# Two graph attention layers: zero matmuls ahead of the first loads, and new orders for the first and last steps

## The chip, the core and the metric

The kernel runs on one core of a Trainium2 chip. The metric is the device time of one execution in microseconds. Names of engines: PE is TensorE, ACT is ScalarE, DVE is VectorE, POOL is GpSimd, SP is SyncE, which issues all transfers.

## The reference

There are 64 graphs with 128 nodes and 256 features, and an adjacency matrix for each. Two layers follow each other, both in fp32 with 8 heads of 32 features:

```python
# layer 0
q, k, v = x @ Wq + bq, x @ Wk + bk, x @ Wv + bv          # split into heads
attn = softmax(where(adj == 0, -inf, q @ k^T / sqrt(32)))
y = (attn @ v) @ Wo + bo + x
x = (y - mean) * rsqrt(var + 1e-5) * gamma + beta
# layer 1
q, k, v = x @ Wq.T + bq, x @ Wk.T + bk, x @ Wv.T + bv
pros = softmax(where(adj == 0, -16384, q @ k^T))
z = v
for _ in range(4):
    z = 0.9 * (pros @ z) + 0.1 * v
y = x + z
x = (y - mean) / sqrt(var + 1e-5) * gamma + beta
```

## The kernel before

Two graphs make a pair, and the 32 pairs pass through a pipeline. Each engine has its own program, a list of calls such as `queries(l, c, p)`: layer, half, pair. The lists of all engines are written out by hand. In each there is a `begin()` for the first steps, `step(t)` for the body that is repeated (from t = 7 to 29), and `end()` for the last ones. A call begins with its waits on semaphores and ends with an increment. As an engine works through its list in order, a call that waits holds all that stands behind it on that engine.

What the calls do, for a pair:

- PE: `queries`, `keys`, `values` are projections. Their operands are split into a high and a low part in fp32r (`xh`, `xl`, `w_hi`, `w_lo`), three products in six matmuls of 256 columns (lines 361 and 370). `scores` (410) is 32 small matmuls. `turn_probs` (423) transposes probabilities, `attend` and `hop` (433) multiply them with values, `output` (370) is the projection with Wo, `turn_x1` (458) and `turn_hop` (478) transpose. `fold_row` and `fold_columns` (509, 520) work constants out of plain fp32 weights once. `last_hop` and `last_turn` (493, 501) do the last pair's four hops by single graphs.
- ACT: `exp_two` does two heads' exponentials, with their sums (1182). `round_w` makes `w_hi`, `split_hi` makes `xh`, `save_x1h` that of layer 1; `save_pT`, `save_v`, `save_oh`, `save_hop` copy from PSUM.
- DVE: `split_w` makes `w_lo` (1589, 1593), `split_lo` and `save_x1l` make `xl`; `save_q` (1629, 1627) and `save_k` (1639) copy queries and keys with their bias; `mask_scores` (1650) adds the mask and finds maxima; `reciprocals` (1659), `save_ol`, `save_y`, `statistics`, `aggregate`, `add_eps`, `normalise` (1733), `add_hop`, `save_fold`; for the end `last_add` (1796), `last_statistics`, `last_scale`, `finish` (1742, 1747) and `last_shift` (1820).
- POOL: `probabilities` (2249) multiplies exponentials by the reciprocals, `inverse_root` (2262), and the terms of the residual and of the output.
- SP: loads and stores. The opening's order is the input of pair 0, weights 0 and 1, the columns, adjacency 0, weight 2, the identity, the input of pair 1, weight 3, adjacency 1, `x` of pair 0, the rows, weights 4 to 6.

Banks of PSUM are shared: queries and values of layer 0 of a pair go to the same one (`ps_q[0]` and `ps_v[0]`), so `values` waits for `save_q`. The opening of PE and of DVE, before `begin()`'s later steps:

```python
# PE                                    # DVE
queries(0, 1, Pair(0))                  split_hi(P0); split_lo(P0); split_w(0)
queries(0, 0, Pair(0))                  # bq0s <- col
keys(0, 0, Pair(0))                     split_w(1)
keys(0, 1, Pair(0))                     split_w(2)
free((q_s[0], Pair(0)))                 # spread_col <- col
values(0, 1, Pair(0))                   save_q(0, Pair(0))
values(0, 0, Pair(0))                   save_k(0, Pair(0))
scores(0, Pair(0))                      make_mask(Pair(0))
```

Of the kernel before, what the change touches and what calls it, by code (L numbers as in the profile page):

```python
# [79 lines left out]
def two_layers(nc, x, x_t, adj, w, rows, cols, ident_d, out):  # L80
    ctx = ExitStack()
    with ctx:
# [21 lines left out]
        NW = 7  # L104
        w_raw = [sb(f"w_raw{i}", [128, C, D]) for i in range(4, NW)]
# [13 lines left out]
        mhalf = sb("mhalf", [128, 2])  # L119

# [60 lines left out]
        ps_fold_bo, ps_fold = F[1], F[3]  # L181
# [60 lines left out]
        mh_s = sem("mhalf_done")  # L242
        fold_r = sem("folds_ready")
# [20 lines left out]
        LAST_EXP = ((2, 4), (2, 4))  # L264
# [77 lines left out]
        def _(pe):  # L342
# [180 lines left out]

            def begin():
                queries(0, 1, Pair(0))
                queries(0, 0, Pair(0))
                keys(0, 0, Pair(0))
                keys(0, 1, Pair(0))
# [15 lines left out]
                pe.wait_ge(fold_s, 3)  # L544
                turn_probs(0, 0, 1, Pair(0))
                free((mx[0][1][1], Pair(0)))
                scores(0, Pair(1))
                free((pT_s[0][0][1], Pair(0)))
                turn_probs(0, 0, 0, Pair(0))
                pe.wait_ge(fold_s, 1)  # L550
                turn_probs(0, 1, 1, Pair(0))
                free((k_s[0], Pair(1)))
                turn_probs(0, 1, 0, Pair(0))
# [4 lines left out]
                keys(0, 0, Pair(2))  # L558
                free((ol_s, Pair(0)))
                output(1, Pair(0))  # L560
                output(0, Pair(0))
                free((v_s[0], Pair(1)))
                queries(0, 0, Pair(2))
                queries(0, 1, Pair(2))
                keys(0, 1, Pair(2))
                free((q_s[0], Pair(2)))
                values(0, 1, Pair(2))
                free((y_s, Pair(0)))
                turn_x1(Pair(0))
                values(0, 0, Pair(2))  # L570
                free((pT_s[0][0][0], Pair(0)))
                queries(1, 1, Pair(0))
                free((x1l_s, Pair(0)))
                keys(1, 1, Pair(0))
                keys(1, 0, Pair(0))
                queries(1, 0, Pair(0))
                free((k_s[0], Pair(2)))
                turn_probs(0, 1, 0, Pair(1))
                free((k_s[1], Pair(0)))
                turn_probs(0, 1, 1, Pair(1))  # L580
                free((mx[0][1][1], Pair(1)))
                scores(1, Pair(0))
                free((q_s[1], Pair(0)))
                turn_probs(0, 0, 1, Pair(1))
                free((pT_s[0][1][0], Pair(1)))
                values(1, 0, Pair(0))
                free((pT_s[0][0][1], Pair(1)))
                turn_probs(0, 0, 0, Pair(1))
                values(1, 1, Pair(0))
                free((pT_s[0][1][1], Pair(1)))  # L590
                attend(Pair(1))
                free((mx[1][1][0], Pair(0)))
                scores(0, Pair(2))
                free((ol_s, Pair(1)))
                output(1, Pair(1))
                output(0, Pair(1))
# [3 lines left out]
                free((v_s[0], Pair(2)))  # L600
                queries(0, 0, Pair(3))
                queries(0, 1, Pair(3))
# [3 lines left out]
                values(0, 0, Pair(3))  # L606
                free((pT_s[0][0][0], Pair(1)))
                turn_probs(0, 0, 1, Pair(2))
                free((x1l_s, Pair(1)))
                keys(1, 1, Pair(1))  # L610
# [3 lines left out]
                keys(1, 0, Pair(1))  # L614
                free((q_s[1], Pair(1)))
                turn_probs(0, 0, 0, Pair(2))
# [3 lines left out]
                turn_probs(0, 1, 0, Pair(2))  # L620
                free((k_s[1], Pair(1)))
                turn_probs(0, 1, 1, Pair(2))
                values(0, 1, Pair(3))
# [4 lines left out]
                free((pT_s[0][1][0], Pair(2)))  # L628
                values(1, 1, Pair(1))
                free((mx[1][0][0], Pair(1)))  # L630
                scores(0, Pair(3))
                free((ol_s, Pair(2)))
# [3 lines left out]
                turn_probs(1, 0, 0, Pair(0))  # L636
                values(1, 0, Pair(1))
# [4 lines left out]
                free((pT_s[1][0][0], Pair(0)))  # L642
                queries(0, 1, Pair(4))
                queries(0, 0, Pair(4))
                free((v_s[1], Pair(1)))
                keys(0, 0, Pair(4))
                keys(0, 1, Pair(4))
                free((q_s[0], Pair(4)))
                hop(0, Pair(0))
# [3 lines left out]
                values(0, 1, Pair(4))  # L653
                free((k_s[0], Pair(4)))
                turn_hop(0, Pair(0))
                free((pT_s[1][1][1], Pair(0)))
                queries(1, 1, Pair(2))
                queries(1, 0, Pair(2))
                free((x1l_s, Pair(2)))
                keys(1, 1, Pair(2))  # L660
                keys(1, 0, Pair(2))
                free((q_s[1], Pair(2)))
                turn_probs(0, 0, 1, Pair(3))
                values(0, 0, Pair(4))
                free((mx[0][1][0], Pair(3)))
# [3 lines left out]
                free((k_s[1], Pair(2)))  # L669
                turn_probs(0, 1, 1, Pair(3))  # L670
                free((z_s[0], Pair(0)))
                turn_probs(0, 1, 0, Pair(3))
                free((pT_s[0][0][0], Pair(3)))
                hop(1, Pair(0))
                free((pT_s[0][1][1], Pair(3)))
                attend(Pair(3))
                free((pT_s[0][1][0], Pair(3)))
                values(1, 1, Pair(2))
                free((mx[1][1][1], Pair(2)))
                scores(0, Pair(4))  # L680
                free((hT_s[1], Pair(0)))
                turn_probs(1, 0, 1, Pair(1))
                free((ol_s, Pair(3)))
                output(0, Pair(3))
                free((v_s[0], Pair(4)))
                turn_hop(1, Pair(0))
                values(1, 0, Pair(2))
                output(1, Pair(3))
# [3 lines left out]
                hop(2, Pair(0))  # L692
                free((pT_s[1][0][1], Pair(1)))
                turn_probs(1, 1, 1, Pair(1))
                free((y_s, Pair(3)))
                turn_probs(1, 1, 0, Pair(1))
# [6 lines left out]
                turn_x1(Pair(3))  # L703
                free((q_s[0], Pair(5)))
                hop(0, Pair(1))
                keys(0, 1, Pair(5))
                free((pT_s[1][1][1], Pair(1)))
                queries(1, 0, Pair(3))
                free((hT_s[0], Pair(1)))
                turn_hop(2, Pair(0))  # L710
                free((x1l_s, Pair(3)))
                keys(1, 1, Pair(3))
                queries(1, 1, Pair(3))
                keys(1, 0, Pair(3))
                free((k_s[0], Pair(5)))
                turn_hop(0, Pair(1))
                free((q_s[1], Pair(3)))
                turn_probs(0, 0, 1, Pair(4))

# [63 lines left out]
            def end():  # L783
# [5 lines left out]
                turn_probs(0, 0, 0, Pair(27))  # L789
                free((z_s[0], Pair(24)))  # L790
                turn_probs(0, 1, 0, Pair(27))
                values(0, 0, Pair(28))
                free((k_s[1], Pair(26)))
                turn_probs(0, 1, 1, Pair(27))
# [8 lines left out]
                free((v_s[0], Pair(28)))  # L803
                turn_hop(1, Pair(24))
                free((hT_s[1], Pair(24)))
                turn_probs(1, 0, 1, Pair(25))
                free((ol_s, Pair(27)))
                output(0, Pair(27))
                output(1, Pair(27))
                free((z_s[1], Pair(24)))  # L810
                queries(0, 0, Pair(29))
                queries(0, 1, Pair(29))
# [1695 lines left out]
```

## Time and profile before

| | |
|---|---|
| median of 3 runs | 775.83 us (775.48 to 776.38) |
| the profiled execution | 775.56 us |
| its span, first to last instruction | 773.7 us |
| PE, ACT, DVE, POOL busy | 97%, 86%, 82%, 71% |

An engine is busy while one of its instructions runs. PE's matmuls are pipelined, so that starts, not durations, tell their rate. The granted clock is the share of PE's full clock that the throttle let through by the records. A wait names the instruction that released the waiting one.

### The profile page before, as it was taken

To read this page: it belongs to the slowest core of one execution; us is meant where nothing else is said; L and a number is where in the kernel's file an instruction comes from. 1 tells how busy PE (TensorE), PEld (TensorE's weight loads), DVE (VectorE), ACT (ScalarE), POOL (GpSimd) and SP (SyncE) were. 2 spreads that over 40 slices of the span, in tenths; PEclk is the share of its full clock that TensorE was granted. 3 is DMA by queue.
4 is the path that set the end of the run, shared out by engine and by line. 5 is a ranking of instruction groups with operands and counts; after the bars stand their busy time and mean duration, and the time that the engine had idled before them with its cause. 6 is when DMAs were issued, how large, how long until landed. Compare 5 with 4: busy or idle time off the path is not lost.

```text
span 773.7 us, 32608 instructions
## 1 busy us (share of the span) xinstructions
PE 751.8 (97%) x11544; PEld 705.6 (91%) x11544; DVE 637.0 (82%) x3101; ACT 667.5 (86%) x2575; POOL 547.7 (71%) x418
## 2 busy tenths in 40 slices
PE   7889999999999999999999999999999999999995
PEld 6778999999999999999999999999999999998883
DVE  5778778888888888888888888888888888899787
ACT  4788999889889889889988989988988988998782
POOL 0435767666777877777777777877777786678886
PEclk9999999999999999999999999999999999999998
DMA  7101011010111101111110111110111110010012
GB/s 242 49 25 48 23 41 31 24 29 23 51 50 50 50 19 33 51 50 51 50 30 24 50 51 50 50 40 28 36 50 51 50 49 32 10 30 3 30 44 69
DMA packets 33247, 34.14 MB, mean 44 GB/s; under 512 B 2368, under 2 KB 28864, under 8 KB 33088
## 3 DMA queue, kind: packets, MB, share of 16 engines
q1 hardware_dynamic: 33088, 32.06, 13.9%
q8 instruction: 95, 1.56, 0.9%
q14 instruction: 64, 0.52, 0.2%
HBM read 23.67 MB, written 8.39 MB: 41 GB/s over the span
## 4 chain that ended last, share of the span: by engine, by line
PE 92%; issue 3%; ACT 2%; POOL 1%; DVE 1%; DMA 0%; DVEq 0%; SPq 0%; POOLq 0%; ACTq 0%
PE psF L361 23%; PE psF L433 18%; PE psF L370 17%; PE psF L423 15%; PE psS L410 9%; PE psF L478 7%; PE psF L458 2%; ACT ex L1182 1%; PE psS L493 1%; POOL pr L2249 1%; DMA pT<-in_w 0%; ACT pT L1193 0%; POOL rstd L2262 0%; PE psF L509 0%; PE psS L501 0%
## 5 line engine op out<-in xcount | busy, mean ns | idle before, releaser
L1182 ACT ACTIVATE ex<-sm,nmax 128x128 f32<-128x128 f32 x1024 | 397.8, 396 | 2.6 <-DVE nmax L1650 2.4
L2249 POOL TENSOR_TENSOR pr<-ex,rec 128x1024 f32<-128x1024 f32 x126 | 241.1, 1914 | 126.0 <-DVE rec L1659 122.5
L1650 DVE CUSTOM_DVE_ANT_0 sm<-psS,mask 128x128 f32<-128x128 f32 x1024 | 228.2, 284 | 42.2 <-PE psS L410 42.1
L1182 ACT ACTIVATION_READ_ACCUMULATOR ex<-sm,nmax 128x1 f32 x1024 | 200.3, 196 | 0.0
L1193 ACT ACTIVATE pT<-psF 128x512 f32<-128x512 f32 x256 | 139.3, 597 | 37.9 <-PE psF L423 37.6
L423 PE MATMUL psF<-ident,pr 128*128 128x128 f32 x1024 | 138.6, 276 | 1.1 <-DVE b_col L1836 0.4
L423 PEld LDWEIGHTS psF<-ident,pr 128*128 128x128 f32 x1024 | 112.5, 141 | 10.9 <-ACT pT L1193 1.3
L361 PE MATMUL psF<-xh,w_hi 128*128 128x256 f32 x512 | 111.9, 300 | 8.8 <-DVE w_lo L1589 5.5
L361 PE MATMUL psF<-xh,w_lo 128*128 128x256 f32 x512 | 103.1, 283 | 0.0
L361 PE MATMUL psF<-xl,w_hi 128*128 128x256 f32 x512 | 102.6, 282 | 0.0
L433 PE MATMUL psF<-pT,z 128*32 128x128 f32 x2976 | 98.4, 274 | 0.4 <-DVE z L1764 0.4
L361 PEld LDWEIGHTS psF<-xh,w_hi 128*128 128x128 f32 x512 | 79.0, 191 | 15.2 <-issue 13.1
L433 PEld LDWEIGHTS psF<-pT,z 128*32 128x32 f32 x2976 | 80.2, 110 | 5.7 <-issue 1.8
L1650 DVE DVE_READ_ACCUMULATOR2_ANT nmax<- 128x1 f32 x1024 | 84.9, 83 | 0.0
L361 PEld LDWEIGHTS psF<-xh,w_lo 128*128 128x128 f32 x512 | 79.5, 191 | 0.0
L361 PEld LDWEIGHTS psF<-xl,w_hi 128*128 128x128 f32 x512 | 79.3, 190 | 0.0
L2270 POOL TENSOR_TENSOR xb<-x_in,bo_row 128x512 f32<-128x512 f32 x32 | 41.7, 1302 | 47.6 <-DVE y L1689 47.6
L410 PE MATMUL psS<-kT,qT 32*128 32x128 f32 x2048 | 75.1, 283 | 0.1
L478 PE MATMUL psF<-ident,hT 128*128 128x128 f32 x496 | 73.5, 273 | 1.0 <-ACT hT L1216 0.9
L410 PEld LDWEIGHTS psS<-kT,qT 32*128 32x128 f32 x2048 | 63.0, 186 | 10.8 <-issue 6.4
L2262 POOL TENSOR_TENSOR rstd<-ve,mhalf 128x2 f32<-128x2 f32 x63 | 47.0, 746 | 36.0 <-DVE ve L1721 35.4
L478 PEld LDWEIGHTS psF<-ident,hT 128*128 128x128 f32 x496 | 57.0, 140 | 2.2 <-ACT hT L1216 1.5
(94 smaller groups left out, 1440.5 us busy)
## 6 DMA issues: line engine op xcount, KB each, us to landing
xt_in<-in_x_t SPq DMA_DIRECT2D x32, 256.0 KB, 3.3
x_in<-in_x SPq DMA_DIRECT2D x32, 256.0 KB, 3.0
out<-o_t SPq DMA_DIRECT2D x30, 256.0 KB, 2.2
adj_in<-in_adj SPq DMA_DIRECT2D x32, 128.0 KB, 2.3
pT<-in_w SPq DMA_DIRECT2D x4, 256.0 KB, 3.9
row<-in_rows SPq DMA_DIRECT2D x1, 768.0 KB, 7.5
w_raw<-in_w SPq DMA_DIRECT2D x3, 256.0 KB, 7.7
out<-o_t SPq DMA_DIRECT2D x4, 128.0 KB, 1.8
```

What stands on the lines that cost most here:

```text
L361: last = nc.tensor.matmul(dst[:, c * T:(c + 1) * T], w_p[e][:, i, kc, c * 128:(c + 1) * 128], x_p[a][:, kc, :], start=(n == 0 and kc == 0) ...
L370: last = nc.tensor.matmul(dst[:, b * D:(b + 1) * D], x_p[a](kc), w_p[e][:, i, kc, :], start=(n == 0 and kc == 0), stop=(n == 2 and kc == C ...
L410: last = nc.tensor.matmul(psS[:, o:o + N], qT[l][r, c, b * N:(b + 1) * N], kT[l][r, c, b * N:(b + 1) * N], start=True, stop=True)
L423: last = nc.tensor.transpose(ps_T[l][b][c][:, g * N:(g + 1) * N], pr[l][:, b, G * c + g, :], ident[:, :])
L433: last = nc.tensor.matmul(dst[32 * g:32 * g + 32, o:o + N], src[:, b, h * HD:(h + 1) * HD], p_T[:, b, h, :], start=True, stop=True)
L478: last = nc.tensor.transpose(ps_u[j][:, o:o + 128], hT[p.parity][:, b * C + c, :], ident[:, :])
L1182: e = nc.scalar.activation(ex[l][:, b, h, :], sm[l][:, b, h, :], ACT.Exp, scale=-1.0, bias=nmax[l][:, b, h:h + 1], accum_out=tot[l][:, b, ...
L1193: nc.scalar.activation(pT[l][p.parity][:, b, G * c:G * c + G, :], ps_T[l][b][c][:, :].rearrange("p (g n) -> p g n", g=G), ACT.Copy).then_i ...
L1650: last = nc.vector.tensor_tensor_reduce(sm[l][:, b, h, :], psS[:, o:o + N], mask[p.parity][:, b, :], -1.0, BIG, ALU.add, ALU.min, nmax[l][ ...
L2249: nc.gpsimd.tensor_tensor(pr[l][:, b, :, :], ex[l][:, b, :, :], rec[l][:, b, :].unsqueeze(2).broadcast_to([128, H, N]), ALU.mult).then_inc ...
L2262: nc.gpsimd.tensor_tensor(rstd[l][:, :], ve[l][:, :], mhalf[:, :], ALU.pow).then_inc(rstd_s[l].sem, 1)
L2270: nc.gpsimd.tensor_tensor(xb[:, :, :], x_in[p.parity][:, :, :], both(bo_row[:, :, :]), ALU.add).then_inc(xb_s.sem, 1)
```

## The change

DVE clears a tile `zeros` of 128x256 as its first instruction. PE waits for that alone and multiplies the tile by itself five times, into the bank of `ps_fold`, ahead of `begin()`; nothing reads the result. All lists of `begin()` and `end()` are reordered, on PE, ACT, DVE and POOL. Step 7 is written out at the end of `begin()`, and the loop runs from 8 to 29. `LAST_EXP`, the count of exponentials that `last_reciprocals` waits for, follows ACT's new order. The list of SP, the bodies of `step(t)` and all helpers stay.

```diff
+        WARM = 5
+        zeros = sb("zeros", [128, 256])
-        LAST_EXP = ((2, 4), (2, 4))
+        LAST_EXP = ((4, 2), (3, 4))
...
+            def keep_warm(times):
+                for _ in range(times):
+                    nc.tensor.matmul(ps_fold[:, :256], zeros[:, :128], zeros[:, :256], start=True, stop=True)
+            pe.wait_ge(zeros_s, 1)
+            keep_warm(WARM)
...
             def begin():                        # PE
                 queries(0, 1, Pair(0))
                 queries(0, 0, Pair(0))
+                keys(0, 1, Pair(0))
                 keys(0, 0, Pair(0))
-                keys(0, 1, Pair(0))
                 free((q_s[0], Pair(0)))
...
                 fold_row(0, 3, ps_fold_bo)
+                free((v_s[0], Pair(0)))
+                queries(0, 1, Pair(1))
                 free((k_s[0], Pair(0)))
+                keys(0, 0, Pair(1))
+                queries(0, 0, Pair(1))
                 keys(0, 1, Pair(1))
-                free((v_s[0], Pair(0)))
-                queries(0, 0, Pair(1))
                 fold_row(1, 6, ps_fold)
-                queries(0, 1, Pair(1))
                 fold_columns()
-                keys(0, 0, Pair(1))
...
                 save_oh(Pair(1))                # ACT
                 exp_two(1, 0, 0, 0, Pair(0), masked=True)
+                save_v(1, Pair(0))
                 save_v(0, Pair(2))
...
+            nc.vector.memset(zeros[:, :], 0.0).then_inc(zeros_s, 1)    # DVE
             split_hi(P0)
...
-                normalise(0, 1, Pair(0))
                 normalise(0, 0, Pair(0))
+                normalise(0, 1, Pair(0))
+                reciprocals(0, 0, Pair(1))
                 split_w(5)
+                save_k(0, Pair(2))
                 save_x1l(Pair(0))
                 reciprocals(0, 1, Pair(1))
                 split_w(6)
-                reciprocals(0, 0, Pair(1))
-                save_k(0, Pair(2))
-                save_k(1, Pair(0))
                 save_q(1, Pair(0))
+                save_k(1, Pair(0))
...
+                normalise(0, 1, Pair(1))
                 reciprocals(0, 0, Pair(2))
-                normalise(0, 1, Pair(1))
+                normalise(0, 0, Pair(1))
...
                 last_add(3, 0)                  # DVE, end
+                last_add(3, 1)
                 last_statistics(0)
+                last_statistics(1)
                 last_aggregate(0)
+                last_aggregate(1)
+                last_scale(0)
+                last_eps(1)
                 last_eps(0)
+                last_scale(1)
                 finish(0, Pair(30))
+                last_shift(1)
                 last_shift(0)
...
             def begin():                        # POOL
+                add_bias(Pair(0))
                 probabilities(0, 0, Pair(0))
                 probabilities(0, 1, Pair(0))
-                add_bias(Pair(0))
...
+                last_hop(0, 1)                  # PE, end
+                last_hop(0, 0)
...
             begin()
-            run(step, 7, 30)
+            run(step, 8, 30)
             end()
```

## Rows read from the trace of the kernel before

**Rows 1.** The page, part 1: busy time, share of the span, instructions.

```profile
PE 751.8 (97%) x11544; PEld 705.6 (91%) x11544; DVE 637.0 (82%) x3101; ACT 667.5 (86%) x2575; POOL 547.7 (71%) x418
```

**Rows 2.** Busy time by stretch: its length, engines, PE clock, DMA.

```profile
5.00:10.00 5.00, 4.48 (x21) 4.51 (x22) 2.86 (x6) 1.26 (x2) 0.00 (x0) 1.00 0.99 302
...
200.00:600.00 400.00, 400.00 (x6228) 381.45 (x6224) 335.00 (x1674) 357.91 (x1395) 299.27 (x226) 1.00 0.15 43
...
760.00:774.00 14.00, 5.87 (x96) 3.33 (x95) 9.50 (x29) 2.49 (x6) 6.96 (x8) 0.78 0.28 95
```

**Rows 3.** Sum of stretches from 5.5 to 90 us, and PE's longest later wait.

```profile
sum 84.50, PE 78.23; mean PE 7.82
...
PE psF L361 <- ACT v L1165: 1.6, 1, 1.6
```

**Rows 4.** Timeline of the first 14 us: start, us, engine, line, operation.

```profile
0.72 0.10 POOL L2241 MEMSET mhalf<- 128x2 f32 x1 [0.29 <-POOLq L2501]
...
3.22 0.43 DVE L1602 CAST xh<-xt_in 128x512 fp32r<-128x512 f32 x1 [3.22 <-DMA xt_in<-in_x_t]
...
5.52 0.77 PE L361 MATMUL psF<-xh,w_hi 128*128 128x256 f32 x2 [5.52 <-DVE w_lo L1589]
...
6.51 0.63 PE L361 MATMUL psF<-xl,w_hi 128*128 128x256 f32 x2
...
7.96 0.69 DVE L1589 TENSOR_TENSOR w_lo<-pT,w_hi 128x512 fp32r<-128x512 f32 x1 [1.31 <-ACT w_hi L1150]
...
8.90 0.68 DVE L1629 SCALAR_TENSOR_TENSOR qT<-psF,bq0s 128x512 f32<-128x512 f32 x1
...
9.50 0.63 PE L361 MATMUL psF<-xh,w_hi 128*128 128x256 f32 x2
...
10.53 0.40 PE L370 MATMUL psF<-w_hi,xh 128*128 128x256 f32 x2
...
11.73 0.40 PE L370 MATMUL psF<-w_hi,xl 128*128 128x256 f32 x2
...
12.06 1.17 PE L410 MATMUL psS<-kT,qT 32*128 32x128 f32 x32
...
13.17 1.13 PE L509 MATMUL psF<-pT,spread_col 128*128 128x256 f32 x4
```

**Rows 5.** Timeline of DVE and POOL near 36 us; durations of line L1593.

```profile
36.07 2.47 DVE L1593 SCALAR_TENSOR_TENSOR w_lo<-w_raw,col,w_hi 128x256 fp32r<-128x256 f32 x2
...
36.23 2.03 POOL L2249 TENSOR_TENSOR pr<-ex,rec 128x1024 f32<-128x1024 f32 x1 [3.50 <-DVE rec L1659]
...
L1593 DVE SCALAR_TENSOR_TENSOR w_lo<-w_raw,col,w_hi x6: 435/474/2122, 27.8 to 36.4; 128x256 fp32r<-128x256 f32 x6
```

**Rows 6.** Timeline of PE, 15 to 80 us; in brackets the idle time before.

```profile
25.46 1.08 PE L433 MATMUL psF<-pT,v 128*32 128x128 f32 x32 [0.26 <-ACT pT L1193]
...
28.06 0.48 PE L370 MATMUL psF<-w_hi,oh 128*128 128x256 f32 x2 [0.33 <-ACT w_hi L1153]
...
36.08 0.47 PE L361 MATMUL psF<-xh,w_hi 128*128 128x256 f32 x2 [1.14 <-ACT xh L1208]
...
40.51 1.17 PE L410 MATMUL psS<-kT,qT 32*128 32x128 f32 x32
...
50.28 0.50 PE L361 MATMUL psF<-xh,w_hi 128*128 128x256 f32 x2 [1.55 <-ACT v L1165]
...
55.30 0.63 PE L423 MATMUL psF<-ident,pr 128*128 128x128 f32 x4 [0.18 <-POOL pr L2249]
```

**Rows 7.** Timeline of ACT: ten exponentials, from the first to what follows.

```profile
28.36 0.40 ACT L1182 ACTIVATE ex<-sm,nmax 128x128 f32<-128x128 f32 x1
...
32.22 0.91 ACT L1153 ACTIVATE w_hi<-w_raw,col 128x256 fp32r<-128x256 f32 x2
```

**Rows 8.** Timeline of the end: the last add and the last write.

```profile
766.90 0.41 DVE L1796 TENSOR_TENSOR y<-psS,zf 128x256 f32<-128x256 f32 x1
...
770.43 0.48 DVE L1820 SCALAR_TENSOR_TENSOR o_t<-o_t,last_rstd,row 128x256 f32<-128x256 f32 x1
```

More of the change, by code:

```diff
@@ L613, in begin @@
                 queries(1, 0, Pair(1))
-                keys(1, 0, Pair(1))
-                free((q_s[1], Pair(1)))
-                turn_probs(0, 0, 0, Pair(2))
+                values(0, 0, Pair(3))
                 free((mx[0][1][1], Pair(2)))
@@ L635, in begin @@
                 free((v_s[0], Pair(3)))
-                turn_probs(1, 0, 0, Pair(0))
-                values(1, 0, Pair(1))
+                queries(0, 0, Pair(4))
+                queries(0, 1, Pair(4))
                 free((y_s, Pair(2)))
@@ new lines, in begin @@
+                free((pT_s[0][0][1], Pair(4)))
+                turn_probs(0, 0, 0, Pair(4))
+                free((z_s[0], Pair(1)))
+                turn_probs(0, 1, 0, Pair(4))
+                free((k_s[1], Pair(3)))
+                turn_probs(0, 1, 1, Pair(4))
+                values(0, 1, Pair(5))
+                free((pT_s[0][0][0], Pair(4)))
+                hop(1, Pair(1))
+                free((pT_s[0][1][1], Pair(4)))
+                attend(Pair(4))
+                free((pT_s[0][1][0], Pair(4)))
@@ new lines, in begin @@
+                hop(3, Pair(0))
+                free((mx[1][1][1], Pair(3)))
+                scores(0, Pair(5))
+                free((hT_s[1], Pair(1)))
+                turn_probs(1, 0, 1, Pair(2))
+                free((v_s[0], Pair(5)))
+                turn_hop(1, Pair(1))
+                free((ol_s, Pair(4)))
+                output(0, Pair(4))
+                output(1, Pair(4))
+                free((z_s[1], Pair(1)))
+                queries(0, 0, Pair(6))
+                free((hT_s[3], Pair(0)))
@@ new lines, in begin @@
+                values(1, 0, Pair(3))
+                queries(0, 1, Pair(6))
+                values(1, 1, Pair(3))
+                free((y_s, Pair(4)))
+                turn_probs(1, 1, 0, Pair(2))
+                free((pT_s[1][0][1], Pair(2)))
+                turn_probs(1, 1, 1, Pair(2))
+                free((q_s[0], Pair(6)))
+                turn_probs(1, 0, 0, Pair(2))
+                free((v_s[1], Pair(3)))
+                keys(0, 0, Pair(6))
+                keys(0, 1, Pair(6))
+                free((pT_s[1][1][1], Pair(2)))
@@ new lines, in begin @@
+                turn_hop(3, Pair(0))
+                free((pT_s[1][1][0], Pair(2)))
+                turn_x1(Pair(4))
+                free((pT_s[1][0][0], Pair(2)))
+                hop(0, Pair(2))
+                free((k_s[0], Pair(6)))
+                hop(2, Pair(1))
+                free((z_s[3], Pair(0)))
+                queries(1, 0, Pair(4))
+                queries(1, 1, Pair(4))
+                free((x1l_s, Pair(4)))
+                keys(1, 0, Pair(4))
+                free((hT_s[0], Pair(2)))
@@ L720, in step @@
+                turn_hop(2, Pair(1))
+                keys(1, 1, Pair(4))
+                free((hT_s[2], Pair(1)))
+                turn_hop(0, Pair(2))
+                free((q_s[1], Pair(4)))
+                turn_probs(0, 0, 1, Pair(5))
             def step(t):
@@ L990, in end @@
                 turn_hop(3, Pair(26))
+                free((z_s[2], Pair(26)))
+                values(0, 0, Pair(31))
+                values(0, 1, Pair(31))
+                free((z_s[3], Pair(26)))
+                turn_probs(1, 0, 1, Pair(28))
                 free((hT_s[3], Pair(26)))
@@ L1036, in end @@
                 free((ol_s, Pair(31)))
+                output(1, Pair(31))
                 output(0, Pair(31))
@@ L1579, in _ @@
             begin()
-            run(step, 7, 30)
+            run(step, 8, 30)
             end()
@@ new lines, in end @@
+                statistics(1, Pair(25))
+                reciprocals(1, 0, Pair(28))
+                save_q(1, Pair(29))
+                add_eps(1, Pair(24))
+                reciprocals(0, 1, Pair(30))
+                save_k(1, Pair(29))
+                add_hop(2, Pair(26))
+                add_hop(0, Pair(27))
+                mask_scores(1, 0, 0, Pair(29))
+                reciprocals(1, 1, Pair(28))
+                mask_scores(1, 0, 1, Pair(29))
+                mask_scores(1, 1, 1, Pair(29))
```

1162 lines of the change are left out of this document (609 added, 553 removed).

## The prediction

> **What bounds the kernel now.** I read the page first: TensorE (PE) is busy for 751.8 of 773.7 us, ScalarE (ACT) 86%, VectorE (DVE) 82%, GpSimd (POOL) 71% [rows 1]. Then busy time by stretch, which tells where PE's missing 22 us lie. From 200 to 600 us PE is busy for 400.0 of 400.0 [rows 2]: the loop of steps has no hole, and the change leaves the body of `step` as it is, so nothing is won or lost there. The holes are at the two ends. PE starts at 5.52 us; between 5.5 and 90 us it is idle for 84.50 - 78.23 = 6.3 us, the longest wait being 1.6 us for `save_v` on ACT [rows 3]. At the end it is busy for 5.87 of the last 14 us [rows 2]. As each part of the loop waits for PE, a microsecond that PE is ahead at 60 us is a microsecond at the end, unless the last steps spend it.
>
> There is a loss that "busy" hides. The timeline of the first matmuls [rows 4] has 14 matmuls of 256 columns between 6.51 and 9.50 us, 214 ns each, and 10 of them between 10.53 and 11.73 us, 120 ns each. The granted clock reads 1.00 over the first of these [rows 2], so that column does not show this; 256 columns in 214 ns is what 1.2 GHz gives, and 2.4 GHz would give half. The change of rate comes at about 10.0 us, some 4.5 us after PE's first matmul at 5.52. 21 matmuls before it at 214 instead of 120 ns cost 2.0 us.
>
> **The change part by part.**
> *The zero tile.* DVE clears 128x256 (0.43 us at most, what its cast of 128x512 takes) while it has nothing else: it waits for the first load until 3.22 us. GpSimd sets its own constant at 0.72 us [rows 4], so PE can begin near 1.1 us. `zeros` is plain fp32 and each such matmul is two records in the trace (`fold_row`, two matmuls, shows x4 in 1.1 us, 0.27 us a record, at the high rate [rows 4]). Ten records cost 2.7 us at that rate and, scaled by 214/120, 4.8 us at the low one; doubled, 5.4 us. The zeros end between 3.8 and 6.5 us, likeliest near 5.9 with the rate changing near 5.6 (1.1 + 4.5). So the first query matmul is late by 0.4 us, at most 1.0, and runs at the high rate.
>
> *What the rate is worth.* `queries` and `keys` of pair 0, 24 matmuls, then take 2.9 us, from 5.9 to 8.8 us, not to 10.5. But `values` writes the bank that `save_q` reads, and DVE does `save_q` only at 8.90 to 9.58, since it stands behind the third weight's split at 7.96, which waits for that weight's rounding [rows 4]. So `values` starts at 9.65 and not at 10.53: 0.9 us of the 2.0 is handed on, and about 0.9 us is now a wait. That wait is also why 0.4 us, even 0.8 us, of late zeros costs nothing: their cover is this wait. If the rate does not rise, the 0.9 falls to 0; if the wait were not there, it would be 2.0 less 0.4.
>
> The Trainium skill (TensorE: Matmul & The Clock Gate, Part 1: The HAM clock gate) says that PE starts at 1.2 GHz until it has been kept busy, that the onset varies from run to run, and that a fit to one count of cold matmuls is unsafe. By the trace alone the gain is 0.9; by a late onset in the changed kernel the first queries would still be slow, and since only a delay beyond 9.65 us counts, the sum would hardly move.
>
> *The orders of the opening.* I walked the new lists against the durations of the old trace. Scores of pair 0 end near 12.3 instead of 13.2 [rows 4], ACT's 16 exponentials of pair 0 begin 0.9 earlier. PE now does all four projections of pair 1 before `fold_row(1, 6)`, so that it comes to it later in its list and a load that lands late is hidden. `fold_row`, `fold_columns` and `save_fold(1)`, `(2)` still stand ahead of the first `turn_probs`, and `attend(Pair(0))` comes near 24.4 against 25.46; `output` near 27.1 against 28.06 [rows 6]: a lead of 1.0.
> Then a cost appears. DVE's `split_w` on two SBUF operands, right behind a reciprocal that releases POOL's multiplication, took 2122 ns where the median is 474, beside POOL's 2.03 us at 36.23 [rows 5]: 1.65 us of waiting. In the old order that hit only `split_w(6)`, after `save_x1l`. In the new one both `split_w(5)` and `split_w(6)` stand directly behind a `reciprocals` of pair 1, and `save_x1l(Pair(0))` comes behind the first of them and `save_k(0, Pair(2))`. Working it through (six pairs of exponentials at 10 in 3.86 us [rows 7] put the reciprocal at 32.3, POOL until 34.5, then 0.4, 0.7 and 0.7 us of DVE), layer 1's `queries` start near 36.2 against 36.08, and its scores near 40.5 against 40.5 [rows 6]: the lead is gone there.
> It comes back behind it. The probabilities of pair 1 are ready 2 to 4 us sooner, `save_v(1, Pair(0))` moves ahead of three pairs of exponentials, and `output(Pair(1))` no longer waits for it: the old wait of 1.6 us [rows 3] goes, and `keys(0, 1, Pair(3))` starts near 48.0 against 50.28 [rows 6]. `turn_x1(Pair(1))` then waits for `normalise`, and `turn_probs` of pair 2 comes near 54.0 against 55.30 [rows 6]. I get a lead of 1.1 to 1.8 us at 55 to 61 us and take 1.4. Bounds: 0, if all that is regained is lost again before PE is full; 3.0, if the 1.65 us is not paid and half of the 6.3 us of holes closes.
>
> *Step 7 written out, the moved masks and waits.* Step 7 stands in `begin` with PE's order of the loop body, so its PE work is the same; SyncE's list does not change. `add_bias(Pair(0))` ahead of the probabilities runs on a POOL that is waiting for the first reciprocal: nothing, and if its input were late it would hold the first probabilities.
>
> *The last steps.* PE's work is the same, in pairs of halves (`last_hop(j, 1)`, `last_hop(j, 0)`) instead of staggered. From the old durations the last `last_turn` ends near 766.4 against 766.66. But DVE now does both halves' statistics, `last_scale` and `finish(0, Pair(30))` behind the last `last_add`: in the old order the last add starts at 766.90 and the last write at 770.43 ends at 770.91, 4.0 us [rows 8]; the new list has about 0.75 us more behind that point and saves as much before it. One `save_pT` fills a hole of ACT ahead of the last pair's exponentials. Together 0, bounds -1.0 and +1.0.
>
> *Sum.* The profiled execution took 775.56 us (span 773.7, 1.9 around it). Opening -1.4, end 0: 774.2. The median of the runs is 775.83, 0.27 above the profiled one; I put the forecast at 774.4. About 0.2%, 1.55 us, is what a measurement of this kernel can tell from no change, so the forecast lies just short of it.
>
> **The rivals.**
> *More of the holes close.* Of 2.0 + 6.3 us in the opening the new order could take over 3, if DVE is not held behind POOL in both splits: the port hold depends on which starts first. 2.0 to 3.5 us faster, about 773.0. For it: the longest old wait [rows 3] names an ACT result that the new list moves forward. Against it: the two splits stand where the old trace shows the hold.
> The Trainium skill (SBUF — State Buffer, Who interferes with whom) says that DVE with two SBUF inputs and GpSimd lock each other out for a whole instruction; by that rule, which the 2122 ns agrees with, both splits pay, and I counted both.
> *The rate changes nothing.* The wait for `save_q` stretches, or zeros do not lift the rate, and the old start of `values` stands: then only the new order counts, about 0.5 us, 775.3. For it: all but 0.9 us is covered by DVE's split at 7.96. Against it: the 0.9 is a plain difference of two starts.
> *Slower.* DVE's hold behind POOL comes a third time on the path: `normalise(0, 0, Pair(1))` stands right behind `reciprocals(0, 0, Pair(2))`, and if POOL's multiplication starts first, `turn_x1`, `save_x1l` and all of layer 1 of pair 1 come 1.65 us later, and so again in the pairs that repeat the pattern. It decides if that happens twice: 3.3 less the lead of 1.4, 1.9 us slower, 777.5. Against it: DVE goes on to the next instruction 0.16 us before POOL wakes (36.07 against 36.23 [rows 5]).
>
> **How the numbers follow.** Forecast (1.0 to 2.0 us faster) 0.38; more holes closed 0.26; nothing gained (within 1.0 us) 0.19; slower 0.17. Of the forecast's own span the part beyond 1.55 us is about half: faster 0.26 + 0.19 = 0.45. Slower by over 0.2% takes the last case: 0.17. Same: the rest, 0.38. The range runs from 772.4 (the opening's bound of 3.0 and some of the end's) to 776.6 (the end's +1.0 with nothing gained).
>
> **What would show it.** In the trace after: ten `zeros` records before 6.5 us; `queries` matmuls at 120 ns; `values` starting at 9.6 to 9.7 us behind `save_q`; `turn_x1`, layer 1's queries and `turn_probs` of pair 2 at the times above; the maximum of `split_w` near 2.1 us twice; PE busy without holes from 80 to 680 us; and from the last `last_add` to the last write 4.7 us. Wrong would be a `values` at 10.5 us, a hole of PE in the loop, or an opening whose idle time grows by over 2 us.

## The result, and the profile after

The changed kernel takes 773.93 us (median of 20 runs, 772.65 to 775.99) against 775.87 us for the kernel before (20 runs, 775.25 to 777.05): a ratio of 0.9976, 95% interval 0.9969 to 0.9983, so 1.9 us or 0.24% faster. The forecast was 774.4 us. Its profiled execution, from which the rows below are, was one of its slower ones: 775.74 us, span 773.5, against 773.7 before.

The page, part 1, and the stretches that answer to [rows 2] and, from 5.5 to 90 us, to [rows 3]; the columns behind the engines are the granted clock, the DMA share and GB/s.

```profile
PE 754.5 (98%) x11554; PEld 710.2 (92%) x11554; DVE 638.2 (83%) x3102; ACT 667.4 (86%) x2575; POOL 548.0 (71%) x418
```

```profile
200.00:600.00 400.00, 400.00 (x6232) 381.43 (x6228) 335.17 (x1673) 357.90 (x1395) 299.04 (x226) 1.00 0.15 43
760.00:774.00 14.00, 5.66 (x100) 3.51 (x92) 9.07 (x26) 2.18 (x6) 6.98 (x7) 0.79 0.23 76
...
sum 84.50, PE 77.10 PEld 70.58 DVE 66.93 ACT 67.45 POOL 38.40; mean PE 8.57 PEld 7.84 DVE 7.44 ACT 7.49 POOL 4.27
```

The loop of steps is full, as before. In the opening PE idles 7.4 us, more than the 6.3 of before, though most stations come earlier. The timeline of the first 12 us, to be held against [rows 4]:

```profile
0.84 0.27 DVE L1943 MEMSET zeros<- 128x256 f32 x1 [0.84 <-PEq L2650]
...
1.17 4.64 PE L530 MATMUL psF<-zeros 128*128 128x256 f32 x10 [1.17 <-DVE zeros L1943]
...
5.68 0.77 PE L364 MATMUL psF<-xh,w_hi 128*128 128x256 f32 x2
...
7.02 0.40 PE L364 MATMUL psF<-xh,w_hi 128*128 128x256 f32 x2
...
9.40 0.68 DVE L1733 SCALAR_TENSOR_TENSOR qT<-psF,bq0s 128x512 f32<-128x512 f32 x1
...
10.14 0.50 PE L373 MATMUL psF<-w_hi,xh 128*128 128x256 f32 x2 [0.34 <-DVE qT L1733]
```

The ten zero records take 4.64 us, and the groups of two query matmuls fall from 0.63 to 0.40 us at 7.02 us, three microseconds sooner than before. `values` starts at 10.14 us here; in the eleven traces of the kernels below that begin with the zeros it starts at 9.11 to 9.91 us. Here the second weight came late (ACT waited 1.83 us for it and rounded it at 6.64 us), and the keys waited. Then PE's waits, to be held against [rows 6], and DVE against [rows 5]:

```profile
32.90 0.63 PE L461 MATMUL psF<-ident,xn 128*128 128x128 f32 x4 [1.58 <-DVE xn L1837]
36.66 0.47 PE L364 MATMUL psF<-xh,w_hi 128*128 128x256 f32 x2 [1.70 <-issue]
40.64 1.17 PE L413 MATMUL psS<-kT,qT 32*128 32x128 f32 x32
...
52.61 0.63 PE L461 MATMUL psF<-ident,xn 128*128 128x128 f32 x4 [1.30 <-DVE xn L1837]
54.41 0.84 PE L426 MATMUL psF<-ident,pr 128*128 128x128 f32 x4 [0.27 <-POOL pr L2388]
```

```profile
32.78 2.47 DVE L1697 SCALAR_TENSOR_TENSOR w_lo<-w_raw,col,w_hi 128x256 fp32r<-128x256 f32 x2
...
36.48 2.47 DVE L1697 SCALAR_TENSOR_TENSOR w_lo<-w_raw,col,w_hi 128x256 fp32r<-128x256 f32 x2
```

The old wait of 1.55 us for `save_v` is gone, two waits for `normalise` and one for `save_x1l` (the one put down to "issue": its DVE work stood behind the split at 32.78) stand in its place, and the split is held twice. What no row of before has is in the next windows:

```profile
54.00:55.00 1.00, 0.73 (x7) 0.62 (x5) 1.00 (x2) 1.00 (x7) 1.00 (x2) 0.85 0.00 0
55.00:56.00 1.00, 1.00 (x7) 1.00 (x6) 0.20 (x1) 1.00 (x5) 1.00 (x2) 0.50 0.00 0
56.00:57.00 1.00, 1.00 (x7) 1.00 (x7) 0.00 (x0) 1.00 (x7) 0.75 (x1) 0.50 0.00 0
57.00:58.00 1.00, 1.00 (x6) 1.00 (x6) 0.15 (x1) 1.00 (x6) 0.00 (x0) 0.50 0.00 0
58.00:59.00 1.00, 1.00 (x10) 1.00 (x9) 0.65 (x2) 0.97 (x6) 0.27 (x1) 0.95 0.00 0
...
748.00:749.00 1.00, 1.00 (x6) 0.70 (x4) 0.69 (x1) 1.00 (x6) 0.42 (x1) 0.50 0.55 185
749.00:750.00 1.00, 0.98 (x21) 0.91 (x23) 0.86 (x4) 0.22 (x2) 0.00 (x0) 0.50 0.00 0
750.00:751.00 1.00, 1.00 (x24) 1.00 (x20) 0.97 (x5) 0.00 (x0) 0.87 (x1) 0.50 0.09 25
```

The granted clock reads 0.50, the 1.2 GHz level, for three slices in the middle of work that PE has ready (before them stand the waits of 1.30 and 0.27 us), and once more at 748 us. Such a stretch is called a fall below. Before the second fall stands a hole (a stretch in which PE has nothing to do), and before the hole DVE's `normalise`, which takes three times the 0.41 us that is its median while POOL works beside it (2.54 us for two operations from 740.95 us, 1.28 us from 744.28):

```profile
747.37 1.74 PE L481 MATMUL psF<-ident,hT 128*128 128x128 f32 x8 [2.00 <-DVE hT L1770]
```

```profile
742.31 1.33 DVE L1837 TENSOR_SCALAR o_t<-y,mv,rstd 128x256 f32<-128x256 f32 x1
...
744.40 1.31 DVE L1837 TENSOR_SCALAR o_t<-y,mv,rstd 128x256 f32<-128x256 f32 x1
...
746.54 0.68 DVE L1770 TENSOR_SCALAR hT<-psF 128x512 f32<-128x512 f32 x1
```

At the very end, against [rows 8]:

```profile
766.37 0.74 DVE L1900 TENSOR_TENSOR y<-psS,zf 128x256 f32<-128x256 f32 x2
...
769.72 0.87 DVE L1924 SCALAR_TENSOR_TENSOR o_t<-o_t,last_rstd,row 128x256 f32<-128x256 f32 x2
```

### The profile page after: what moved, and what is told of

The parts are those of the page before. It is cut to its first block, busy times and chain, and to the rows that moved or that the text cites. A ratio compares the mean times of both kernels' runs of the same rounds, so it can differ in the third digit from the quotient of the medians.

```text
span 773.5 us, 32629 instructions
## 1 busy us (share of the span) xinstructions
PE 754.5 (98%) x11554; PEld 710.2 (92%) x11554; DVE 638.2 (83%) x3102; ACT 667.4 (86%) x2575; POOL 548.0 (71%) x418
## 4 chain that ended last, share of the span: by engine, by line
PE 91%; issue 3%; DVE 2%; POOL 1%; DMA 1%; ACT 0%; SPq 0%; DVEq 0%; POOLq 0%; ACTq 0%
PE psF L364 23%; PE psF L436 19%; PE psF L373 17%; PE psF L426 15%; PE psS L413 9%; PE psF L481 7%; PE psF L461 2%; POOL pr L2388 1%; DMA pT<-in_w 1%; DVE sm L1754 0%; POOL xb L2409 0%; DVE w_lo L1697 0%; POOL rstd L2401 0%; PE psS L496 0%; DVE hT L1770 0%
## 5 line engine op out<-in xcount | busy, mean ns | idle before, releaser
L1288 ACT ACTIVATE hT<-psF 128x512 f32<-128x512 f32 x93 | 55.3, 597 | 8.2 <-PE psF L436 8.1
```

The lines of the kernel that those rows point to most:

```text
L1288: nc.scalar.activation(hT[p.parity][:, :, :], ps_h[j][:, :].rearrange("p (a n) -> p a n", n=N), ACT.Copy, scale=1.0 - ALPHA).then_inc(hT_s ...
```

## The experiments

The theory ahead of the first four runs: the gain is the opening's, the zeros give 0.5 to 0.9 us of it and the new orders the rest, and the last steps give nothing. The first four take the change apart. Each ratio is to the kernel before, run beside it.

**The zeros alone.** The kernel before with the tile and its matmuls, all orders the old ones:

```diff
+        WARM = 5
+        zeros = sb("zeros", [128, 256])
+        zeros_s = sem("zeros_done")
...
+            pe.wait_ge(zeros_s, 1)
+            keep_warm(WARM)
...
+            nc.vector.memset(zeros[:, :], 0.0).then_inc(zeros_s, 1)
```

> The five zero matmuls and the memset alone, in the old orders. My theory (the wait for save_q hands on 0.9 us of the 2.0 us that the low rate costs): values start near 9.65 instead of 10.53 us and the time falls by 0.5 to 0.9 us, to about 775.0. Rival (the rate's 2.0 us is handed on whole): about 773.9. Rival (it is hidden, as DVE and ACT set the pace up to 60 us): no change, 775.8.

Measured: 775.04 us (774.51 to 775.84) against 775.70, ratio 0.9991 (0.9982 to 1.0): the size that was expected, on an interval that just reaches no change. In its trace `values` starts at 9.40 us, 1.1 us before [rows 4], and the loop is 1.0 us ahead at its beginning (second table below) and at its end (scores at 738.91 against 739.96 us).

**The orders alone.** The changed kernel without the memset, its wait and the matmuls:

```diff
-        WARM = 5
+        WARM = 0
...
-            pe.wait_ge(zeros_s, 1)
-            keep_warm(WARM)
```

> All new orders with neither the memset nor the zero matmuls. If the new orders bring the larger part, as I put it (0.5 us of 1.4 in the opening, or more), 774.5 to 775.3; if nearly all of the change's 1.9 us is the clock's, no faster than before, 775.5 to 776.5, since these lists were laid for an early values.

Measured: 774.27 us (773.47 to 776.04), 0.9984 (0.9975 to 0.9993), a little faster than the 774.5 to 775.3 of the theory. PE's first lines:

```profile
5.62 0.77 PE L364 MATMUL psF<-xh,w_hi 128*128 128x256 f32 x2 [5.62 <-ACT w_hi L1220]
...
8.32 0.63 PE L364 MATMUL psF<-xh,w_hi 128*128 128x256 f32 x2
8.75 0.45 PE L364 MATMUL psF<-xh,w_lo 128*128 128x256 f32 x2
9.04 0.40 PE L364 MATMUL psF<-xl,w_hi 128*128 128x256 f32 x2
...
10.01 0.51 PE L373 MATMUL psF<-w_hi,xh 128*128 128x256 f32 x2
```

Without zeros the first matmuls are at 214 ns, as before, but the rate changed 3.1 us after the first of them where it took 4.5 us in [rows 4]. So what the zeros save depends on the execution: here `values` starts at 10.01 us without them.

**The opening alone.** Zeros, the new `begin` and the old last steps:

```diff
             def end():
...
-                last_hop(0, 1)
-                last_hop(0, 0)
...    (all of end() and LAST_EXP as before the change)
```

> Zero matmuls and the new opening with step 7 written out, but the old last steps. My theory puts the whole gain here and 0 at the end: same time as the changed kernel, 773.9, within 0.5. Rival, from the trace after (PE has a hole of 2.0 us at 745 us in the new last steps, and the clock is halved behind it): the old end is better, 772.5 to 773.3.

Measured: 774.35 us (772.93 to 776.04), 0.998 (0.997 to 0.9989), within the 0.5 us of the theory; the old last steps are not better.

**The last steps alone.** Zeros, the old `begin` and the new last steps:

```diff
             def begin():
...    (all of begin() as before the change)
```

> Zero matmuls, the old opening and the new last steps. If the end is worth 0: the time of the kernel with zeros alone. If the new end is what gains, because its chain of hops starts sooner: 1 us or more below that kernel. If its hole of 2.0 us and the halved clock cost it: 0.5 to 1.5 us above that kernel.

Measured: 775.34 us (774.17 to 776.29), 0.9994 (0.9985 to 1.0003), which is not told from the 0.9991 of the zeros alone. Its trace has the hole of 2.0 us, up to 747 us, and a granted clock of 0.88 in 740 to 750 us, where the two kernels with the old last steps read 1.00.

**What the four say together.** The opening carries the change: the new one with the zeros has all of it (0.998), the new end adds nothing to the zeros that can be told from none. But the sum is loose, since the same kernel's executions lie 3 us apart. Each execution has its mean granted clock beside its time, and the times sort by it (medians of n executions):

| kernel | 0.996 to 0.998 | 0.994 and 0.995 | 0.992 and 0.993 |
|---|---|---|---|
| before (21 runs beside the last three experiments) | 775.65 (21) | none | none |
| changed | 772.65 (1) | 773.56 (12) | 775.51 (7) |
| zeros_only | 775.04 (11) | none | none |
| orders_only | none | 773.99 (8) | 775.99 (3) |
| new_opening | 773.09 (5) | 774.56 (4) | 776.02 (2) |
| new_end | 774.41 (2) | 775.55 (9) | none |

One stretch of three slices at half the clock lowers the mean over 773 us by 0.002 (3 x 0.5 / 773). So the columns are read as executions with none, one and two falls; all fourteen traces bear it out (0.992 with two falls in the changed kernel, `hop_first` and `fill_opening_again`, 0.994 and 0.995 with one in `orders_only` and `new_end`, 0.996 to 0.998 with none in the other nine). It is a reading and not a count: the last 14 us, in which PE is mostly idle, have a granted clock of 0.70 to 0.81 in every trace, which alone moves the mean by up to 0.002. That was not in the prediction at all, and it made a new theory: holes of 1.3 to 2.0 us, which the new orders have at 31, 35, 52 and 745 us, bring a fall, and a fall costs 1 to 2 us. Against it from the start: the kernel before has holes of 1.14 and 1.55 us at 36 and 50 us, and no fall in the 80 executions that were run beside the experiments.

**The holes filled.** Ten zero matmuls into the four holes, writing a bank that the next real work overwrites (the matmul of `keep_warm` writes `dst`):

```diff
-            def keep_warm(times):
+            def keep_warm(times, dst=ps_fold):
...
+                keep_warm(2, ps_x1)
                 turn_x1(Pair(0))
...
+                keep_warm(3, ps_q[1])
                 queries(1, 1, Pair(0))
...
+                keep_warm(2, ps_x1)
                 turn_x1(Pair(1))
...
+                keep_warm(3, ps_u[0])
                 turn_hop(0, Pair(30))
```

> The changed kernel with more zero matmuls in PE's four longest later holes (2, 3, 2 before turn_x1 of pair 0, layer 1's queries of pair 0 and turn_x1 of pair 1, 3 before turn_hop(0) of pair 30). Theory: it is these holes that let the clock fall to 1.2 GHz for 3 to 4 us behind them (granted 0.50 at 55 to 58 and at 748 to 751 us in the trace after), so that the granted clock stays 1.00 up to the last matmul and the time falls by 1.0 to 2.5 us against the changed kernel, to 771.5 to 772.9 where before is at 775.8, with less spread. Rival (the clock's falls are off the path or come regardless of the holes): same as the changed kernel, 773.9, falls still there.

Measured: 773.27 us (772.21 to 774.99), 0.9969 (0.9959 to 0.998), six of seven executions at 0.996 to 0.998, where the changed kernel has one of twenty. The falls are all but gone, as in the theory, but 773.27 us lies outside its 771.5 to 772.9: the median is 0.7 us below that of the changed kernel, on intervals that overlap. Its windows (columns as above):

```profile
50.00:60.00 10.00, 9.25 (x94) 8.14 (x93) 6.92 (x32) 9.26 (x43) 8.27 (x7) 1.00 0.09 27
740.00:750.00 10.00, 9.23 (x167) 7.74 (x165) 9.81 (x37) 8.86 (x32) 8.16 (x8) 1.00 0.09 29
```

**The hop's save first.** DVE does `save_hop(0, Pair(30))` and the two masks ahead of the two stretched `normalise`:

```diff
-                normalise(1, 1, Pair(27))
                 mask_scores(1, 1, 1, Pair(31))
-                normalise(1, 0, Pair(27))
-                last_reciprocals(0, 1)
                 mask_scores(1, 1, 0, Pair(31))
                 save_hop(0, Pair(30))
+                normalise(1, 1, Pair(27))
+                normalise(1, 0, Pair(27))
+                last_reciprocals(0, 1)
```

> The changed kernel with DVE's save_hop(0) of pair 30 ahead of two normalise of pair 27 and one last_reciprocals, which in the trace after took 1.33 and 1.31 instead of 0.41 us each beside POOL's work. Theory: the hole of 2.0 us at 745 to 747 us shrinks to under 0.9, the clock does not fall behind it, and the end comes 1.0 to 2.0 us sooner: 772.0 to 772.9. Rival (ACT's eight pairs of exponentials up to 749 us set the end anyway): under 0.4 us.

Measured: 774.29 us (771.81 to 775.43), 0.9976 (0.9966 to 0.9986): no gain, so the rival held. PE's waits show the stall moved to the next result of DVE:

```profile
747.21 1.06 PE L481 MATMUL psF<-ident,hT 128*128 128x128 f32 x8 [0.90 <-DVE hT L1770]
749.74 1.52 PE L436 MATMUL psF<-pT,z 128*32 128x128 f32 x48 [1.46 <-DVE z L1868]
```

Its trace had two falls, and both in the opening (granted 0.50 in 22 to 24 us and in 56 to 58 us), none at the end. What stands before the first is a wait of 0.47 us, and the changed kernel has the same wait (0.50 us at 20.96) with no fall behind it:

```profile
20.73 0.66 PE L426 MATMUL psF<-ident,pr 128*128 128x128 f32 x4 [0.47 <-DVE b_col L1940]
```

**The splits first.** The two splits ahead of the reciprocals that start POOL's multiplication, the step of the prediction on DVE's hold:

```diff
-                reciprocals(0, 0, Pair(1))
                 split_w(5)
+                reciprocals(0, 0, Pair(1))
                 save_k(0, Pair(2))
                 save_x1l(Pair(0))
-                reciprocals(0, 1, Pair(1))
                 split_w(6)
+                reciprocals(0, 1, Pair(1))
```

> The changed kernel with split_w(5) and split_w(6) each ahead of the reciprocals that release POOL, not behind. Theory (the term of the prediction in which DVE is held 1.65 us by POOL's multiplication): both splits fall from 2.47 to about 0.9 us, layer 1's queries of pair 0 start near 35.2 instead of 36.7 us, and PE's hole of 1.70 us shrinks to 0.3; 0.4 to 1.5 us of that is left at 60 us and at the end. Rival (a lead at 36 us is taken by the next wait, for normalise and the exponentials at 51 us): layer 1's queries sooner, but turn_probs of pair 2 and the end at the same time, within 0.3 us.

Measured: 772.44 us (771.67 to 773.75), 0.9961 (0.9949 to 0.9974). DVE and PE:

```profile
32.09 0.88 DVE L1697 SCALAR_TENSOR_TENSOR w_lo<-w_raw,col,w_hi 128x256 fp32r<-128x256 f32 x2
...
34.67 1.07 DVE L1697 SCALAR_TENSOR_TENSOR w_lo<-w_raw,col,w_hi 128x256 fp32r<-128x256 f32 x2
```

```profile
34.96 0.48 PE L364 MATMUL psF<-xh,w_hi 128*128 128x256 f32 x2 [0.57 <-issue]
```

A pair of splits in 0.9 to 1.1 us in place of 2.47, the wait 0.57 in place of 1.70: the theory's side. With `hop_first`'s edit added, 772.19 us (771.07 to 773.26), 0.9954 (0.9942 to 0.9966), which is not told from `splits_first`:

> The two edits of splits_first and hop_first together. If both theories hold and PE is full between, the gains add up: 1.4 to 3.0 us below the changed kernel, about 771.8. If the opening's lead is taken by the next wait: as hop_first alone.

**Which hole matters.** The version with all ten, first without the three of the end (`fill_opening_only`), then without the seven of the opening (`fill_end_only`). The first edit:

```diff
-                keep_warm(3, ps_u[0])       # fill_opening_only
                 turn_hop(0, Pair(30))
```

> The changed kernel with seven of the ten added zero matmuls: two ahead of turn_x1(Pair(0)), three ahead of layer 1's first queries, two ahead of turn_x1(Pair(1)); none at the end. Theory (PE's holes of 1.2 to 1.7 us near 31, 35 and 52 us bring the low clock at 55 us, and the hole of 2.0 us at 745 us brings the low clock there, each by itself): granted 1.00 in 40 to 60 us in every case, and a fall still to be seen after 745 us; 773.5 us, 0.3 above the version with all ten. Rival (only the end's fall costs, since the hole there follows whatever lies before): no faster than the changed kernel's 773.9, and its slowest runs still at 775.5 or more.

> The changed kernel with three added zero matmuls ahead of turn_hop(0, Pair(30)), in the hole of 2.0 us at 745 us, and none in the opening. Theory: the granted clock stays at 1.00 after 740 us, the fall at 50 to 60 us (1.6 us of lost time) still comes in some of the executions; 773.6 us, with runs up to 775.5. Rival (the opening's fall is made good before the end, as the lead of 2.0 us at 740 us is spent in the hole at 745 us anyway): as fast as the version with all ten, 773.3, with runs closer together.

Measured: the opening filled 775.04 us (772.63 to 775.55), 0.9984 (0.9975 to 0.9992), six of eleven executions with two falls. The theory's 773.5 was wrong; the rival's "no faster than the changed kernel" held. The end filled 773.17 us (772.05 to 775.99), 0.9973 (0.9964 to 0.9982), seven of ten with none. It lies between the theory's 773.6 and the rival's 773.3 and decides neither. Filling the hole at 745 us alone does what all ten did, to within what the runs can tell. But if the end brings one fall, where does the opening, whose holes were filled, get its own? The same kernel once more:

> The version with seven added zero matmuls in the opening and none at the end once more, for its trace: nine of its eleven executions had a mean granted clock of 0.992 to 0.995, but the profiled one 0.996, so that the trace doesn't show where the clock fell. Theory (the hole of 2.0 us ahead of turn_hop(0, Pair(30)) brings the fall): if this execution is one of 0.995 or less, the low clock stands in 745 to 755 us and nowhere between 20 and 60 us. Rival (falls in the opening come without the holes that were filled): a stretch of 0.5 to 0.9 in 10 to 60 us.

Measured: 774.38 us (772.59 to 775.52), 0.9983 (0.9971 to 0.9994); its profiled execution had a clock of 0.992. Windows and PE's waits:

```profile
20.00:30.00 10.00, 8.73 (x80) 8.14 (x81) 7.73 (x41) 6.70 (x18) 2.01 (x2) 0.83 0.11 29
...
745.00:750.00 5.00, 3.03 (x48) 2.85 (x52) 4.88 (x21) 3.38 (x18) 3.26 (x3) 0.76 0.17 57
```

```profile
20.58 1.11 PE L426 MATMUL psF<-ident,pr 128*128 128x128 f32 x4 [0.81 <-DVE b_col L1943]
```

Both sides are half right: the end fell, as the theory has it, and the opening fell too, in 20 to 24 us, behind a wait of 0.81 us that nobody had filled. In `fill_opening_only` the same wait (0.74 us) was followed by no fall. Of the 19 executions of this kernel, ten have two falls by their clock, of the changed kernel seven of twenty. So the hole of the end is tied to the end's fall, but nothing here shows that the three holes filled in the opening bring the opening's: with them filled it comes as often.

**Both mends.** The splits first, and zeros in the holes that this leaves (two, one, two and three):

> The changed kernel with split_w(5) and split_w(6) each ahead of its reciprocals and zero matmuls in the holes that this leaves: two ahead of turn_x1(Pair(0)), one ahead of layer 1's first queries, two ahead of turn_x1(Pair(1)), three ahead of turn_hop(0, Pair(30)). If the clock falls still take time from the version with the splits alone (772.4, whose runs reach from 771.7 to 773.8), this one is steadier and takes 771.7 to 772.0, clock 0.998 in nearly every run. Rival (the holes are spent either way, and the added matmuls run into the start of real work by 0.1 to 0.5 us each): 772.4 to 773.0.

Measured: 771.33 us (770.97 to 772.45), 0.9944 (0.9932 to 0.9956), four of five executions without a fall. It has the lowest median of all, 4.3 us below the kernel before, against 1.9 for the change; its interval overlaps that of `splits_and_hop`.

## Why the prediction was right

The time lies 0.5 us from the forecast of 774.4. Against the prediction's own bound of 0.2%, 0.24% is faster, but the interval (0.17% to 0.31%) reaches across the bound. The steps fared unevenly: the end of the zeros, the start of `values` and the double hold were right, the worth of the new orders and of the last steps was too small, and the falls of the clock were left out.

*The zeros* held: end 5.8 us (forecast 5.9), no cost from being late. The rate changed at 6.9 us, not 5.6, so a few queries were slow, and as the prediction argued it moved little, since only what is later than `save_q` counts. `values` at 9.65 was 10.14 in the trace shown and 9.11 to 9.91 in the others, 9.44 in the middle: 1.1 us before [rows 4]. Worth of the zeros by themselves: 0.7 us by the medians and 1.0 by the trace, forecast 0.9.

*The opening* held station by station in the trace shown: `attend` 24.89 (24.4), `output` 27.50 (27.1), layer 1's queries 36.66 (36.2), scores 40.64 (40.5), `keys(0, 1, Pair(3))` 48.34 (48.0), `turn_probs` of pair 2 54.41 (54.0), all late by 0.1 to 0.5 us. The double hold of the splits was there, twice 2.47 us. It was charged at 1.65 us at 36 us; what it costs in the loop is less (0.8 us by the traces of `splits_first` and `fill_end_only`, below, whose `values` start together). What the forecast had not seen is the wait of 1.58 us for `normalise` at 32.90; it mattered little, since the queries then waited for `save_x1l` anyway.

*The sum* is where terms were mis-sized. The last `scores` that the views show near 100 us stand in the loop's order in every kernel, and PE has done the same matmuls by then, zeros aside (1058 to 1060 records from 5.5 us on where none are added). So two differences take an execution apart: from the start of `values` to these scores, and from them to the end of the span. The falls are those between 5.5 and 760 us.

| trace | `values` | scores near 100 us | between | to the end | falls |
|---|---|---|---|---|---|
| before | 10.53 | 101.58 | 91.1 | 672.1 | none |
| zeros_only | 9.40 | 100.61 | 91.2 | 672.1 | none |
| new_opening | 9.36 | 99.07 | 89.7 | 672.0 | none |
| orders_only | 10.01 | 99.74 | 89.7 | 672.0 | one, at 746 us |
| changed | 10.14 | 101.44 | 91.3 | 672.1 | two, at 55 and 748 us |
| new_end | 9.72 | 101.03 | 91.3 | 672.2 | one, at 748 us |
| fill_end_only | 9.14 | 98.92 | 89.8 | 671.3 | none |
| splits_first | 9.11 | 98.13 | 89.0 | 671.3 | none |
| splits_filled | 9.37 | 98.13 | 88.8 | 671.4 | none |

The new orders of the opening are worth 1.4 us (91.1 and 91.2 against 89.7 and 89.8), where the prediction had 0.5 of its 1.4; with the 1.1 us of `values` the opening's lead is 2.5 us, near its bound of 3.0. A fall in the opening takes 1.5 us of it: the step from `turn_probs` of pair 2 to the next scores takes 5.85 us with the fall in the changed kernel and 4.31 without in `fill_end_only`. So "opening -1.4" was too small by about 1.1. A loss that the prediction left out takes it back in part: seven of twenty executions have two falls and lie near 775.5, the other thirteen near 773.5, and the median comes out 0.5 us from the forecast. That it lies so near is in part luck. A lead at 100 us did reach the end unspent, as the prediction had it.

Where the lead comes from was not as forecast either. It was worked out as holes that close; but from 5.5 us to these scores PE idles 7.3 us in `new_opening` (busy 86.24 of 93.57) against 6.3 in `zeros_only` (88.85 of 95.11), for the same number of records within one. The busy time is what shrank, by 2.6 us, of which the later rise of the rate in `zeros_only` makes 0.5 (its first three groups of two take 1.29 us, those of `new_opening` 0.81). Two matmuls are recorded for 0.40 us while the next two start after 0.24, so a short stop of PE hides in what is counted as busy; in which groups the stops went was not worked out.

*The last steps* were put at 0, within 1.0. With the new ones it is 671.1 to 671.4 us from the scores to the end in the seven traces where the clock holds and 672.0 to 672.2 where it falls, against 672.0 and 672.1 with the old: they gain 0.6 to 1.0 us, and the fall behind their hole of 2.0 us takes it back. It came in four of the six traces that have this hole, and by the clocks in most executions: `new_end`, whose opening is the old one, has nine of eleven at 0.994 or 0.995, `zeros_only` none. From the second of the last adds, at 766.70 us, to the end of the last write it is 3.9 us, forecast 4.7, before 4.0. Together it comes to nothing measurable, but by a gain and a loss, not by quiet.

*Of the rivals*, "more of the holes close" has the number of an execution without a fall (773.0; 772.65 for the changed kernel, 773.09 for `new_opening`) but not its mechanism: both splits were held, and PE's holes grew. The slower one (its 777.5 was counted from the profiled execution and not from the median) did not come: `normalise` of pair 1 takes its plain 0.41 us at 51.64 and at 52.11 us, and POOL wakes at 52.27, when the second has started. A hold like the one feared there came at 742 and 744 us, in the last steps, with 1.33 and 1.31 us; `normalise` reads one tile and two columns there, and no run takes POOL's work away from beside it. For the splits one does: the Trainium skill (SBUF — State Buffer, Who interferes with whom) says that a DVE instruction with two SBUF inputs contends with a GpSimd instruction that reads SBUF, and `splits_first` agrees with it here, 0.88 and 1.07 against 2.47 us.

What stays open: why a hole is followed by a fall in one execution and not in the next (0.47 and 0.81 us at 20 us with a fall, 0.50 and 0.74 without; 1.6, 1.7 and 1.3 us in `fill_end_only` with none), what in the new orders of the opening brings falls that `zeros_only` and the kernel before never have, and whether the falls of `new_opening`, whose last steps are the old ones, are all in the opening: its one trace has none.

## What to carry to other kernels

When every engine's list is dealt anew, don't read its worth from the idle time of the bounding engine: here that grew while the lead did, and behind some waits the clock fell, which cost more than the waits. Compare two traces by the distance between the same two instructions of the list instead. Try a matmul that nobody reads in a hole that can't be closed (it helped at the end, not in the opening), and look at the spread of the runs and their mean clock before a median is read as one number. And put a DVE instruction on two SBUF operands ahead of the one that releases GpSimd's long operation, not behind it.

## What the runs showed of the hardware

PE's granted clock fell to 0.50, the 1.2 GHz level, in the middle of the work, each time for about 3 us (whole slices of 1 us at 0.50: 21 to 24 us in `fill_opening_again`, 55 to 58 and 748 to 751 us in the changed kernel), after waits of PE of 0.8, of 1.3 and 0.3, and of 2.0 us; in `hop_first` it fell at 21 us after one of 0.5 us. Waits of the same lengths stand in other traces with no fall. Two matmuls of 256 columns started every 0.43 us in the first of these stretches (projections at 21.92 and 22.35 us) and every 0.24 us behind it, as 214 and 120 ns each. In the kernel before, whose longest waits between 5.5 and 760 us are 1.55 and 1.14 us, none of 80 executions shows a mean clock below 0.996. The Trainium skill (TensorE: Matmul & The Clock Gate, A second HAM failure mode: psum-queue depth-cycling) tells of a kernel whose short idle gaps between groups of matmuls made the clock go back and forth; the traces here agree in that the clock fell behind short waits, though only once or twice an execution, at 1.5 us a fall in the opening and 0.8 us at the end.

The granted clock still does not show the low rate at the start: 1.00 in 5.5 to 10 us, with matmuls at 214 ns until 6.9 us. How soon the rate rises there varies from execution to execution: 3.1 us after the first matmul in `orders_only`, 4.5 us in the kernel before with the same start, and 5.7 us after the first zeros in the changed kernel. In `fill_opening_only` the ten records of the same zeros take 3.85 us and not 4.64, so there it rose before they had ended.
